# The last three of 32 attention items: low part of the heads and layer norm issued on VectorE instead of GpSimd

### What is the reference?

```python
def _layernorm(x, g, b):
    m = x.mean(-1, keepdims=True)
    v = ((x - m) ** 2).mean(-1, keepdims=True)
    return (x - m) / jnp.sqrt(v + 1e-05) * g + b

x = _layernorm(x + _attn(x, x, x, sa_wq, ..., True), ln1_g, ln1_b)
x = _layernorm(x + _attn(x, encoder_output, encoder_output, ca_wq, ..., False), ln2_g, ln2_b)
x = _layernorm(x + _moe(x, router_w, router_b, e_w1, e_b1, e_w2, e_b2), ln3_g, ln3_b)
```

### What does the change do?

For items 29, 30 and 31 VectorE computes `ot_lo` with one operation over both tiles, and the layer norm with two operations a tile: (y - mean) * g, and then that times rstd, plus b. GpSimd still computes rstd and issues the store. Before, GpSimd used three operations a tile for the norm and one a tile for `ot_lo`. For the other 29 items nothing changes but the names of semaphores (`pool_ot` is now `lo_made`, `pool_z` is `z_made`, `pool_out` is `out_made`).

```diff
+def is_late(it):
+    return it >= ITEMS - 3
...
@block.gpsimd
-                if there(fin):
+                if there(fin) and not is_late(fin):
                     eng.wait_ge(act_ot, done(fin))
                     for i in range(DC):
                         last = g.tensor_tensor(ot_lo[:, i, :], ot[:, i, :], ot_hi[:, i, :].bitcast(F32), ALU.subtract)
-                    last.then_inc(pool_ot, 1)
+                    last.then_inc(lo_made, 1)
                 if there(norm):
...
                     eng.wait_ge(pool_eps, done(norm))
+                    wait(eng, out_made, done(norm - 1))
                     g.tensor_tensor(rstd[:, :], var_eps[:, :], minus_half[:, :], ALU.pow).then_inc(pool_rstd, 1)
                     eng.wait_ge(pool_rstd, done(norm))
+                    if not is_late(norm):
...                      (the three operations a tile of before)
+                    eng.wait_ge(out_made, done(norm))
                     g.dma_start(out[norm - B] if is_cross(norm) else x1[norm], x_out[j][:, :, :]).then_inc(stored[j], 16)
...
@block.vector
+            def normalise(it):
+                j = it % 2
+                k = "2" if is_cross(it) else "1"
+                eng.wait_ge(dve_mean, done(it))
+                eng.wait_ge(out_made, done(it - 1))
+                for t in range(ST):
+                    last = v.scalar_tensor_tensor(out=z[:, t, :], in0=y[j][:, t, :], scalar=mean_var[j][:, t, 0:1],
+                                                  in1=row["g" + k][:, :], op0=ALU.subtract, op1=ALU.mult)
+                last.then_inc(z_made, 1)
+                eng.wait_ge(z_made, done(it))
+                eng.wait_ge(pool_rstd, done(it))
+                eng.wait_ge(stored[j], 16 * (it // 2))
+                wait(eng, pe_x2t, done_cross(it - 2))
+                for t in range(ST):
+                    last = v.scalar_tensor_tensor(out=x_out[j][:, t, :], in0=z[:, t, :], scalar=rstd[:, t:t + 1],
+                                                  in1=row["b" + k][:, :], op0=ALU.mult, op1=ALU.add)
+                last.then_inc(out_made, 1)
...
                         last.then_inc(dve_mean, 1)
+                    if p == 2 and there(fin) and is_late(fin):
+                        eng.wait_ge(act_ot, done(fin))
+                        v.tensor_tensor(ot_lo[:, :, :], ot[:, :, :], ot_hi[:, :, :].bitcast(F32), ALU.subtract).then_inc(lo_made, 1)
+                    if p == 2 and there(norm) and is_late(norm):
+                        normalise(norm)
```

More of the change, by code:

```diff
@@ L185, in attention_program @@
         act_xt, act_ct, act_q, act_k, act_v = sem("act_xt"), sem("act_ct"), sem("act_q"), sem("act_k"), sem("act_v")
-        act_exp, act_ot, pool_ot = sem("act_exp"), sem("act_ot"), sem("pool_ot")
+        act_exp, act_ot, lo_made = sem("act_exp"), sem("act_ot"), sem("lo_made")
         act_m = sem("act_m")
@@ L191, in attention_program @@
         dve_stats, dve_mean = sem("dve_stats"), sem("dve_mean")
-        pool_res, pool_eps, pool_rstd, pool_z = sem("pool_res"), sem("pool_eps"), sem("pool_rstd"), sem("pool_z")
+        pool_res, pool_eps, pool_rstd, z_made = sem("pool_res"), sem("pool_eps"), sem("pool_rstd"), sem("z_made")
         pe_x2t, pe_lg, act_x2t, act_lg = sem("pe_x2t"), sem("pe_lg"), sem("act_x2t"), sem("act_lg")
         tables_chain = sem("tables_chain")
-        pool_gain, pool_out = sem("pool_gain"), sem("pool_out")
+        z_gained, out_made = sem("z_gained"), sem("out_made")
         w_dram = {"sq": sa[0], "sk": sa[2], "sv": sa[4], "so": sa[6],
@@ L401, in _ @@
-                    last.then_inc(pool_out, 1)
-                    eng.wait_ge(pool_out, done(norm))
+                    if not is_late(norm):
+                        wait(eng, out_made, done(norm - 1))
+                        for t in range(ST):
+                            last = g.tensor_scalar(z[:, t, :], y[j][:, t, :], mean_var[j][:, t, 0:1], rstd[:, t:t + 1],
+                                                   ALU.subtract, ALU.mult)
+                        last.then_inc(z_made, 1)
+                        eng.wait_ge(z_made, done(norm))
+                        for t in range(ST):
+                            last = g.tensor_tensor(z[:, t, :], z[:, t, :], row["g" + k][:, :], ALU.mult)
+                        last.then_inc(z_gained, 1)
+                        eng.wait_ge(z_gained, done(norm))
+                        wait(eng, stored[j], 16 * (norm // 2))
+                        wait(eng, pe_x2t, done_cross(norm - 2))
+                        for t in range(ST):
+                            last = g.tensor_tensor(x_out[j][:, t, :], z[:, t, :], row["b" + k][:, :], ALU.add)
+                        last.then_inc(out_made, 1)
@@ L578, in turn_heads @@
                 wait(eng, act_ot, done(it - 1))
-                wait(eng, pool_ot, done(it - 1))
+                wait(eng, lo_made, done(it - 1))
                 v.transpose(ot[:, :, :].rearrange("p c t -> p (c t)"),
@@ L621, in _ @@
                         eng.wait_ge(dve_stats, done(norm))
-                        wait(eng, pool_z, done(norm - 2))
+                        wait(eng, z_made, done(norm - 2))
                         for t in range(ST):
@@ L641, in _ @@
                             eng.wait_ge(pool_res, done(fin))
-                            wait(eng, pool_z, done(fin - 2))
+                            wait(eng, z_made, done(fin - 2))
                             v.tensor_tensor(y[k][:, :, :], misc[2][:, :].rearrange("p (t d) -> p t d", t=ST),
@@ L872, in _ @@
                             eng.wait_ge(act_ot, done(fin))
-                            eng.wait_ge(pool_ot, done(fin))
+                            eng.wait_ge(lo_made, done(fin))
                             output(fin, 0)
```

### What did one profiled run look like?

The page is one execution under the profiler, slowest core; times in us unless marked ns, Lnnn a source line. Parts: engine busy times, 40 slices in busy tenths (PEclk is TensorE's granted clock), DMA queues, the critical chain, the costliest instruction groups (busy, mean ns, idle before and its releaser), DMA issues. The chain is left out here.

```text
span 1295.5 us, 32530 instructions
## 1 busy us (share of the span) xinstructions
PE 1143.1 (88%) x11271; PEld 978.5 (76%) x11271; DVE 984.0 (76%) x1749; ACT 848.7 (66%) x1676; POOL 619.9 (48%) x865
## 2 busy tenths in 40 slices
PE   4599999999999999999872359999999999999865
PEld 4478788877776777776452259999999999999843
DVE  2458888888899888888744958888888887888545
ACT  2245565555566666665540169999999998999645
POOL 3004655556445545445434525544554555455258
PEclk9679999999999999999875579999999999999988
DMA  5777788778778877877200377766776677677175
GB/s 126 169 172 165 179 178 177 173 183 178 174 188 183 171 188 186 168 179 168 45 17 19 130 243 239 247 227 216 245 244 219 225 248 232 204 247 243 46 221 178
DMA packets 144389, 234.51 MB, mean 181 GB/s; under 512 B 21280, under 2 KB 114976, under 8 KB 138144
## 3 DMA queue, kind: packets, MB, share of 16 engines
q1 hardware_dynamic: 132512, 203.77, 59.6%
q0 software_dynamic: 10048, 28.85, 6.7%
q10 hardware_dynamic: 1728, 0.53, 0.2%
HBM read 175.98 MB, written 56.39 MB: 179 GB/s over the span
## 5 line engine op out<-in xcount | busy, mean ns | idle before, releaser
L430 ACT ACTIVATE probs<-t_bank 128x768 f32<-128x768 f32 (+1 forms) x256 | 235.2, 919 | 226.1 <-PE t_bank L719 122.5
L1408 DVE TENSOR_TENSOR wl<-w_raw,wh 128x512 fp32r<-128x512 f32 x312 | 215.4, 692 | 23.6 <-ACT wh L1374 2.7
L1374 ACT ACTIVATE wh<-w_raw 128x512 fp32r<-128x512 f32 x312 | 198.8, 639 | 6.6 <-PEq L968 6.6
L542 DVE TENSOR_REDUCE maxima<-s_bank 128x4 f32<-128x1024 f32 x128 | 156.0, 1219 | 42.2 <-PE s_bank L682 41.6
L1450 PE MATMUL h_bank<-xh,wh 128*128 128x256 f32 x624 | 180.5, 289 | 1.5 <-DVE xl L1412 1.5
L375 POOL TENSOR_TENSOR ot_lo<-ot,ot_hi 128x256 fp32r<-128x256 f32 x64 | 45.4, 728 | 279.2 <-ACT ot_hi L500 279.2
L1402 DVE TENSOR_TENSOR hl<-h,hh 128x256 fp32r<-128x256 f32 x312 | 133.0, 426 | 60.4 <-ACT h L1364 55.3
L1450 PE MATMUL h_bank<-xl,wh 128*128 128x256 f32 x624 | 177.2, 284 | 0.0
L1450 PE MATMUL h_bank<-xh,wl 128*128 128x256 f32 x624 | 176.7, 283 | 0.0
L1432 PE MATMUL y_bank<-wh,hl 128*128 128x256 f32 x624 | 176.0, 282 | 0.0
L1432 PE MATMUL y_bank<-wh,hh 128*128 128x256 f32 x624 | 175.5, 281 | 0.4 <-DVE hl L1402 0.4
(11 more groups left out here) (270 smaller groups left out, 2871.6 us busy)
## 6 DMA issues: line engine op xcount, KB each, us to landing
w_raw<-in_L_xattn_e_w_dram SPq DMA_DIRECT2D x78, 1024.0 KB, 5.4
q_stack<-qk_bounce SPq DMA_DIRECT2D x64, 256.0 KB, 4.5
k_stack<-qk_bounce SPq DMA_DIRECT2D x64, 256.0 KB, 7.5
qk_bounce<-q_hi SPq DMA_DIRECT2D x64, 128.0 KB
qk_bounce<-q_lo SPq DMA_DIRECT2D x64, 128.0 KB
qk_bounce<-k_hi SPq DMA_DIRECT2D x64, 128.0 KB
qk_bounce<-k_lo SPq DMA_DIRECT2D x64, 128.0 KB
q_stack<-qk_bounce SPq DMA_DIRECT2D x64, 128.0 KB, 4.8
```

The source lines that it names most:

```text
L430: a.activation(probs[g % 2][:, 2 * (p % 2):2 * (p % 2) + 2].rearrange("p h a s -> p h (a s)")[:, :, 0:cols], t_bank[:, :].rearrange("p (h ...
L542: v.tensor_reduce(maxima[s][:, :, half, :, i].rearrange("p q c -> p c q"), s_bank[:, :].rearrange("p (c q k) -> p c q k", c=2, q=ST), axis ...
L1374: a.activation(piece(wh[near.parity], j), piece(w_raw[near.parity], j), ACT.Copy).then_inc(act_w, 1)
L1408: v.tensor_tensor(piece(wl[near.parity], j), piece(w_raw[near.parity], j), piece(wh[near.parity], j).bitcast(F32), ALU.subtract).then_inc( ...
```

### How long did it take before?

| | |
|---|---|
| median of 3 runs | 1302.01 us (1296.03 to 1303.0) |
| profiled execution | 1297.35 us, its span 1295.5 us |
| PE busy | 1143.1 us, 88% |
| DVE busy | 984.0 us, 76% |
| ACT busy | 848.7 us, 66% |
| POOL busy | 619.9 us, 48% |
| attention ends | about 697.6 us after the start of the span |

### What was predicted before the run?

The prediction took the drain of attention to be bound by a serial chain, not an engine's throughput. Last logits at 685.6 + 3.95 = 689.5 instead of 697.6 save 8.1 us: 1302.0 less 8.1 gives 1294 us, range 1288 to 1299.

### Faster or slower?

Change in run time: -0.56%.

| | before | after |
|---|---|---|
| median | 1302.14 us (1296.03 to 1304.65, 6 runs) | 1293.37 us (1288.9 to 1300.77, 6 runs) |
| ratio to before | | 0.9944, 95% interval 0.9917 to 0.9970 |
| profiled execution, its span | 1297.35, 1295.5 us | 1289.66, 1287.9 us |
| attention ends | 697.58 us | 690.35 us |
| from there to the end | 597.9 us | 597.6 us |

By the ratio the kernel is faster by 0.56%, about 7.3 us; the interval goes from 3.9 to 10.8 us, and the two medians lie 8.8 us apart. In the profiled executions the turning of the last item's heads starts at 676.78 us before and at 676.82 after; from there to the last copy of the logits it takes 20.80 us before and 13.53 us after. I call this stretch the drain. It is 7.27 us shorter, which is nearly all of the 7.6 us between the two spans.

The account below looks back on a forecast made before the run.

Parts of the forecast that it names:

- a serial chain through GpSimd: Drain of the attention pipeline: bound by a serial chain, not an engine's throughput; last logits end at 689.5 instead of 697.6 us.
- The low part, 0.6 us earlier: After the last heads: ot_lo shortens from 1.40 to about 0.69 us; output product and y come 0.6 us earlier, mean at 683.5.
- Item 30's norm fits under the output product: In the drain: four operations of at most 0.475 us fit there; turn and logits move up to 681.7, ending at 685.6.
- Item 31's norm, 0.95 us, a short wait for rstd, 0.95 us: In the drain, after item 31's mean at 683.5: these two steps and the wait end at about 685.5 us.
- Turn and logits, 3.95 us behind the last tile: End of the drain: turning, logits and their copy take 3.95 us after 685.6, so the last logits end at 689.5.
- Next to nothing in the full cycles: Items 29 and 30, steady part: VectorE gets some 2.6 us more a cycle but idles there; up to 1 us lost.
- The way to a slower time, a longer spell of low clock: TensorE's clock stays at five tenths one 32.4 us slice more, costing some 16 us: 1310 us; slower by over 0.5%: 0.03.

### Why was the prediction right?

What was predicted was 1294 us, a gain of 8.1 us, from one claim: at the end of attention the time is set by a serial chain through GpSimd. That holds. **The main cause of the gain is that the layer norms of items 30 and 31 left GpSimd: item 31's no longer stands there for 2.99 us behind item 30's, and it takes 2.47 us instead of 6.50 us.** From the turning of the last heads to the last logits the profiled execution took 20.80 us before and 13.53 us after, 7.27 us less. With only the norms of items 29 to 31 moved this stretch was 14.37 us, with only the low part moved 20.03 us, and with both moved for item 29 alone 20.83 us.

The measured times agree with this, but less sharply. The ratio 0.9944 is 7.3 us, its interval (0.9917 to 0.9970) goes from 3.9 to 10.8 us, and the medians differ by 8.8 us. That 7.3 us is so near to the 7.27 us of the drain is partly luck. The interval leaves open whether the gain is over 0.5%, which was given a chance of 0.70.

The 7.02 us saved between item 31's mean and the last logits are made of two parts. Before, the mean was ready at 684.08, GpSimd took it up at 687.07 when it was through with item 30 (2.99 us of queue), and needed 6.50 us for the norm; after, the norm takes 2.47 us with its wait for rstd. With the low part and item 30's norm on VectorE the queue was gone and 2.93 us with it. With the low part and item 31's norm on VectorE the whole stretch took 16.14 us: item 31 still waited 2.68 us for item 30's norm on GpSimd, by the order that the program sets, and 0.71 us for item 30's logits on TensorE. The norm also has fewer operations than before, two a tile instead of three. No run separates this from the change of engine; as an estimate, a third pass of the measured 0.88 us would make the norm 3.4 us, so most of the 4.0 us is the engine.

- **The low part, 0.6 us earlier.** It was given as a shift of everything behind it. The output product did start 0.66 us earlier after the turning (2.35 us, not 3.01), but it ran at a granted clock of 0.50 (1.2 GHz) from its first matmul, where before the first three were at the higher level, and y came only 0.25 us earlier. With the norm still on GpSimd the earlier mean was worth nothing: it waited 3.5 us for GpSimd, and the 0.77 us gained this way came from GpSimd's earlier start.
- **Item 30's norm fits under the output product.** It does: x_out is ready at 680.95, the product ends at 682.07. Its turn starts at 681.87 and its logits end at 685.77, where 681.7 and 685.6 were forecast.
- **Item 31's norm, 0.95 us, a short wait for rstd, 0.95 us.** The two steps took 0.88 us each, but the wait was 0.67 us, since GpSimd's two small operations took 0.48 and 0.84 us beside VectorE's norm instead of 0.18 and 0.71. From mean to tile it took 2.47 us, not the 2.0 us of the forecast. These 0.47 us, and 0.33 us by which the mean was later than forecast (the first point), are the difference between 8.1 and 7.3 us. So the mechanism was right, and the sum was a tenth too large.
- **Turn and logits, 3.95 us behind the last tile.** Measured 3.96 us (686.39 to 690.35), and item 30's were out of the way: TensorE waited for item 31's tile.
- **Next to nothing in the full cycles.** The low part and norm of item 29 alone gave a ratio of 1.0000 (0.9974 to 1.0026). These cycles are not quiet, though: the stretch of three from the turning of item 28's heads to that of item 31's took from 56.7 to 66.6 us over the eight profiles, with TensorE's granted clock at 0.79 and 0.64. Both profiles of the kernel before are at the short end and all six of changed kernels took 62 us or more. A loss of a microsecond or two there stays possible, and its cause open.
- **The way to a slower time, a longer spell of low clock.** The spell at five tenths, behind attention, did not grow: the stages there took 597.9 us before and 597.6 us after. A slower clock came ahead of it, in the full cycles: 5.18 us more over four cycles, in an execution that had been 5.14 us ahead until then.

### What carries over to other kernels?

At the end of a software pipeline an engine that is 48% busy on average can be the bottleneck, because two of its pieces from different cycles come together there with nothing to hide them. In the drain of the kernel before, GpSimd was busy for 14.95 of 20.80 us. Look at which queue the last items stand in, and move both neighbours: on top of the low part, one of the two norms took 3.4 or 3.9 us off the drain, and both took 6.5 us (7.5 us counted from item 31's mean, as the output product ran at a lower granted clock with both). An earlier input for a stage that stands in a queue is worth nothing; with the low part alone the mean was ready 1.3 us earlier and the time did not change (ratio 1.0001, 0.9977 to 1.0024).

### What did the runs show of the hardware?

In these traces GpSimd and VectorE slow each other down even on tiny operands. The addition for two elements per partition on GpSimd takes 0.18 us when VectorE does nothing and 0.54 us beside the subtraction of a 128x512 tile on VectorE (both with the change):

```profile
657.50 0.18 POOL L387 TENSOR_TENSOR var_eps<-mean_var,eps 128x2 f32<-128x2 f32 x1 [8.47 <-DVE mean_var L652]
...
678.37 0.66 DVE L656 TENSOR_TENSOR ot_lo<-ot,ot_hi 128x512 fp32r<-128x512 f32 x1
678.54 0.54 POOL L387 TENSOR_TENSOR var_eps<-mean_var,eps 128x2 f32<-128x2 f32 x1 [16.09 <-DVE mean_var L652]
```

It goes the other way as well: the pair of operations on z took 1.67 us on VectorE beside GpSimd's low part, and 0.88 us with only GpSimd's two small operations beside it in the drain with the change. The Trainium skill, GPSIMD Engine Reference, section Specifications, says that GpSimd shares its SBUF interfaces with VectorE and contends with VectorE's instructions that have two SBUF inputs. The traces agree, by the numbers above.

The subtraction for one tile of 128x256 takes 0.70 us on GpSimd (two in 1.40 us) and 0.33 us on VectorE (a 128x512 one in 0.66 us), a factor of 2.1. The Trainium skill, GPSIMD Engine Reference, section Engine selection, gives about 2 for operations with two inputs, which the traces bear out, and calls those with one input roughly line-rate. The norm's first operation on GpSimd, one tile and two per-partition scalars, took 1.22 us a tile, against 0.70 us for the ones with two inputs. So on GpSimd one input was not cheaper here; but this operation has two arithmetic steps, and no run has it on VectorE, so the traces don't settle the comparison.
